# B and C of a Mamba mixer's opening in eight steps of a pair of tiles, with the first block's work between the steps

## What was changed

B and C are computed in eight steps of two tiles: first B and C of groups 0 to 3 through all four quarters of the tokens, then those of groups 4 to 7. The tiles after the convolution lie in a ring of two pairs (`bc_pair`) of their own, and the inputs of the taps in two of the four parts of `a_flat`; the other two parts and `wts` are free for the first block's first two chunks. The weights of the second pair of tiles are split into the buffers of the output weights (`wo`). Between the steps stand, on each engine's queue, parts of the first block's work: the split of its weights, its input products, its taps, its turn, and the scans of its first two chunks. The decays of the last two chunks are loaded after the last taps, and the last products are evicted by VectorE after the weighing of these chunks.

```diff
--- before.py
+++ after.py
...
-STORE_DECAYS = 1
...
-            bc_odd = early.enter_context(nc.sbuf_tensor("bc_odd", [P, BC_TILES, BLK], F32))
+            bc_pair = early.enter_context(nc.sbuf_tensor("bc_pair", [P, 2, 2, BLK], F32))
...
-        bc_c = [wts[:, :, :], bc_odd[:, :, :]]
+        def bc_raw_of(i2):
+            return bc_raw[:, 2 + i2, :]
+
+        wo_bc = [w[:, :, :].rearrange("p c d -> p (c d)").rearrange("p (i k n) -> p i k n", i=2, k=KD) for w in wo]
+
+        def bc_weights(part, i):
+            return w_grp[part][:, i, :, :] if i < 2 else wo_bc[part][:, i - 2, :, :]
...
-        def bc_tile(pe, q, i):
-            m = q * BC_TILES + i
+        def bc_tile(pe, s, i2):
+            j, q, m = s // NQ, s % NQ, 2 * s + i2
             if q == 0:
-                pe.wait_ge(bw_split, i + 1)
+                pe.wait_ge(bw_split, 2 * j + i2 + 1)
             pe.wait_ge(mid.xt_used, (q + 1) * QT)
-            if m >= 2:
+            if s >= BC_STEPS - 2:
+                pe.wait_ge(in_taken, 2 * (s - (BC_STEPS - 2)) + i2 + 1)
+            elif m >= 2:
...
-        def bc_products(pe, q, j):
-
-            m = q * 2 + j
-            pe.wait_ge(bc_silu, q * BC_TILES + 2 * j + 2)
+        def bc_step(pe, s):
+            bc_tile(pe, s, 0)
+            bc_tile(pe, s, 1)
+
+        def bc_products(pe, s):
+
+            pe.wait_ge(bc_silu, 2 * s + 2)
             pe.wait_ge(mid.xt_used, NT)
-            if m:
-                pe.wait_ge(g_out[0], 2 * m)
-                pe.wait_ge(g_out[1], 2 * m)
-                pe.wait_ge(b_out_sb, m)
+            if s:
+                pe.wait_ge(g_out[0], 2 * s)
+                pe.wait_ge(g_out[1], 2 * s)
+                pe.wait_ge(b_out_sb, s)
+            if s == BC_STEPS - 2:
+                pe.wait_ge(tok_ready, QT)
...
             if b.tb == 0:
                 pe.wait_ge(w_split, b.in_group(IN_TILES, i + 1))
-            if i in (ZA, ZB) or b.n == 1:
+            if b.first:
+                pe.wait_ge(bc_taken, 2 * (BC_STEPS - 3) + 1 + i)
+            elif i in (ZA, ZB):
                 pe.wait_ge(in_taken, b.count(IN_TILES, i - 1))
-            elif b.first:
-                pe.wait_ge(bc_taken, NQ * BC_TILES - 1 + i)
+            elif b.n == 1:
+                pe.wait_ge(bc_taken, 2 * BC_STEPS - 1 + i)
...
-        def bc_take(act, q, i):
-
-            m = q * BC_TILES + i
-            n = [0, 2, 1, 3][i]
+        def bc_take(act, s, i2):
+
+            j, q, m = s // NQ, s % NQ, 2 * s + i2
+            n = 2 * i2 + j
             act.wait_ge(bc_done, m + 1)
-            if q >= 2:
-                act.wait_ge(g_done, 2 * q - 3 + i // 2)
-                act.wait_ge(b_done, 2 * q - 3 + i // 2)
-                if i % 2:
-                    act.wait_ge(c_stored[i // 2], 16 * (q - 1))
-            if q:
-                act.wait_ge(bc_conv, m - BC_TILES + 1)
+            if s >= 2:
+                act.wait_ge(g_done, s - 1)
+                act.wait_ge(b_done, s - 1)
+                if i2:
+                    act.wait_ge(c_stored[s % 2], 16 * (s // 2))
+            if s:
+                act.wait_ge(bc_conv, m - 1)
             act.sem_inc(waited, 1)
-            src = banks[i % 2]
-            nc.scalar.copy(bc_raw[:, i, 0:PAD], bc_raw[:, i, BLK:BLK + PAD] if q % HALVES else no_steps[:]).then_inc(bc_kept, 1)
-            nc.scalar.activation(bc_c[q % 2][:, i, :], src[:], ACT.Identity, bias=parb[:, Q_LB, n:n + 1], scale=parb[:, Q_LM, n:n + 1])
+            src, raw = banks[i2], bc_raw_of(i2)
...
+            for s in range(NQ, BC_STEPS):
+                store_g(s - 1)
+                store_c(s)
+            sp.wait_ge(bc_conv, 2 * BC_STEPS)
+            load_a(sp, b, 2)
+            load_a(sp, b, 3)
             load_wo(sp, 0)
-            for j in range(2):
-                sp.wait_ge(g_stored[j], 2 * NQ * 16)
-                sp.wait_ge(b_stored[j], NQ * 16)
-                sp.wait_ge(c_stored[j], NQ * 16)
+            store_g(BC_STEPS - 1)
...
+            for s in range(1, BC_STEPS):
+                if s + 1 < BC_STEPS:
+                    bc_take(act, s + 1, 0)
+                bc_silu_part(act, s, 0)
+                g_evict(act, nc.scalar.copy, s - 1, 0)
+                if s + 1 < BC_STEPS:
+                    bc_take(act, s + 1, 1)
+                bc_silu_part(act, s, 1)
+                b_evict(act, s - 1)
+                if s == 1:
+                    act.wait_ge(da_ready, 1)
+                    nc.scalar.activation(sp_c, sp_b, ACT.Exp).then_inc(a_near, 1)
+                    nc.scalar.activation(sp_d, sp_b, ACT.Exp, scale=1.0 / 32).then_inc(a_far, 1)
+                    for n in range(5):
+                        act.wait_ge(a_far, n + 1)
+                        nc.scalar.activation(sp_d, sp_d, ACT.Square).then_inc(a_far, 1)
+                if s == 2:
+                    split_w_hi(act, b, XA)
+                    split_w_hi(act, b, XB)
+                    act.wait_ge(dt_turned, 1)
+                    nc.scalar.copy(dt_tok[:], banks[6][:]).then_inc(dt_tok_made, 1)
+                if s == 4:
+                    take_in(act, b, XA)
+                    take_in(act, b, XB)
+                    split_w_hi(act, b, ZA)
+                    split_w_hi(act, b, ZB)
+                if s == 5:
+                    silu_x(act, b, 0)
+                    silu_x(act, b, 1)
+                    take_in(act, b, ZA)
+                    take_in(act, b, ZB)
+                if s == 6:
+                    act.wait_ge(dt_tok_made, 1)
+                    for c in range(QT):
+                        tokens_x(act, b, c)
+            g_evict(act, nc.scalar.copy, BC_STEPS - 1, 0)
+            b_evict(act, BC_STEPS - 1)
...
-            for q in range(1, NQ):
-                for i in range(BC_TILES):
-                    convolve_bc(dve, st, q, i)
-                    if q == 1 and i == 1:
-                        decays()
-                    if i % 2 == 0:
-                        g_evict(dve, nc.vector.tensor_copy, q - 1, i // 2, 1)
-            split_w_lo(dve, b, XA)
-            split_w_lo(dve, b, XB)
-            split_w_lo(dve, b, ZA)
-            split_w_lo(dve, b, ZB)
-            convolve(dve, st, b, 0)
-            convolve(dve, st, b, 1)
-            g_evict(dve, nc.vector.tensor_copy, NQ - 1, 0, 1)
-
-            dve.wait_ge(g_done, 2 * NQ - 2)
-            dve.wait_ge(b_done, 2 * NQ - 2)
-            dve.wait_ge(c_stored[0], 16 * (NQ - 1))
-            dve.wait_ge(c_stored[1], 16 * (NQ - 1))
-            dve.wait_ge(ident4_made, GH)
-            scan_decay(dve, b, 0)
-            scan_decay(dve, b, 1)
-            decay_b(dve, b, 0)
-            weigh(dve, b, 0)
...
+            for s in range(2, BC_STEPS):
+                convolve_bc(dve, st, s, 0)
+                convolve_bc(dve, st, s, 1)
+                if s == 2:
+                    decays()
+                if s == 5:
+                    convolve(dve, st, b, 0)
+                g_evict(dve, nc.vector.tensor_copy, s - 1, 1)
+                if s == 3:
+                    split_w_lo(dve, b, XA)
+                    split_w_lo(dve, b, XB)
+                if s == 5:
+                    split_w_lo(dve, b, ZA)
+                    split_w_lo(dve, b, ZB)
+                    convolve(dve, st, b, 1)
+                if s == 6:
+                    dve.wait_ge(ident4_made, GH)
+                    scan_decay(dve, b, 0)
+                    scan_decay(dve, b, 1)
+                    decay_b(dve, b, 0)
+                    weigh(dve, b, 0)
             scan_decay(dve, b, 2)
             scan_decay(dve, b, 3)
             decay_b(dve, b, 1)
             weigh(dve, b, 1)
-            dve.wait_ge(g_stored[0], 2 * NQ * 16)
+            g_evict(dve, nc.vector.tensor_copy, BC_STEPS - 1, 1)
+            dve.wait_ge(g_out[1], 2 * BC_STEPS)
...
-            for q in range(1, NQ):
-                for i in range(BC_TILES):
-                    bc_tile(pe, q, i)
-                    if i % 2 == 0:
-                        bc_products(pe, q - 1, i // 2)
-            b = At(0, 0)
-            in_tile(pe, b, XA)
-            in_tile(pe, b, XB)
-            pe.wait_ge(dt_ready, 1)
-            for c in range(QT):
-                last = nc.tensor.transpose(banks[6][:, c * P:(c + 1) * P], sp_a[:, c * P:(c + 1) * P], ident[:])
-            last.then_inc(dt_turned, 1)
-            bc_products(pe, NQ - 1, 0)
-            in_tile(pe, b, ZA)
-            bc_products(pe, NQ - 1, 1)
-            in_tile(pe, b, ZB)
+            for s in range(BC_STEPS):
+                if s + 2 < BC_STEPS:
+                    bc_step(pe, s + 2)
+                bc_products(pe, s)
+                if s == 1:
+                    pe.wait_ge(dt_ready, 1)
+                    for c in range(QT):
+                        last = nc.tensor.transpose(banks[6][:, c * P:(c + 1) * P], sp_a[:, c * P:(c + 1) * P], ident[:])
+                    last.then_inc(dt_turned, 1)
+                if s == 3:
```

(138 more changed lines are left out.)

74 lines of the change are left out of this document (20 added, 54 removed).

## What the kernel has to compute

```
x = x + 0.5 * ffn(layernorm(x))
h = layernorm(x)
z, xBC, dt = split((h @ W_in + b_in) * mup)       # 2048 | 2048 + 2*8*32 | 32
xBC = silu(conv4_causal(xBC) + conv_b)
x, B, C = split(xBC)                              # 32 heads x 64 | 8 x 32 | 8 x 32
dt = softplus(dt + dt_bias);  a = exp(dt * -exp(A_log))
state[t] = a[t] * state[t-1] + dt[t] * x[t] (x) B[t]
y = state[t] . C[t] + D * x
y = rmsnorm_by_group(y * silu(z)) * norm_w
x = x + y @ W_out + b_out
x = x + 0.5 * ffn(layernorm(x))
```

## Baseline

| | |
|---|---|
| median of 3 runs | 1335.95 us (1335.3 to 1339.88) |
| the profiled execution's own time | 1335.63 us |
| its span in the profile, mean granted clock | 1333.6 us, 0.946 of full speed |
| busy over the span: TensorE (PE), VectorE (DVE), ScalarE (ACT), GpSimd (POOL) | 85%, 74%, 42%, 23% |
| TensorE busy, 290 to 310, 310 to 330, 330 to 350 us | 16.59, 9.22, 19.87 us |
| TensorE busy, 350 to 370, 370 to 390, 390 to 410 us | 14.74, 10.96, 19.38 us |
| VectorE busy, 290 to 310, 310 to 330, 330 to 350 us | 9.05, 17.04, 13.99 us |
| VectorE busy, 350 to 370, 370 to 390, 390 to 410 us | 11.88, 13.64, 15.15 us |
| TensorE busy, 430 to 450 us (blocks) | 20.00 us |
| granted clock, in the six stretches from 290 us | 0.97, 0.60, 1.00, 0.83, 0.83, 0.83 |

### One profiled run, no edit

One profiled execution on the slowest core, in us unless ns is written; L12 is line 12 of the kernel. 1 busy time (PEld: TensorE's weight loads), 2 busy tenths in 40 slices (PEclk: granted clock), 3 DMA queues, 4 the chain that ended last, 5 costly groups with the idle time before them and its releaser, 6 DMA issues.

```text
span 1333.6 us, 26523 instructions
## 1 busy us (share of the span) xinstructions
PE 1136.3 (85%) x7827; PEld 912.7 (68%) x7828; DVE 989.9 (74%) x1610; ACT 556.1 (42%) x1265; POOL 303.1 (23%) x276
## 2 busy tenths in 40 slices
PE   5758997385879999999999999999999997499970
PEld 5736786274657777778777777777777784378860
DVE  6663343886759998998989989989989997533436
ACT  2501111357645554554546454545555455111110
POOL 2034563120001111111111111111111122265640
PEclk9999999597879999999999999999999998699995
DMA  9559643857675333333432424333334325884439
GB/s 354 216 203 412 227 158 124 279 81 165 229 179 120 102 104 107 112 86 89 125 107 73 124 81 114 88 115 104 95 90 121 86 74 196 312 321 166 161 120 376
DMA packets 113935, 213.34 MB, mean 160 GB/s; under 512 B 13758, under 2 KB 41002, under 8 KB 109510
## 3 DMA queue, kind: packets, MB, share of 16 engines
q1 hardware_dynamic: 96688, 150.59, 36.3%
q0 software_dynamic: 16896, 61.88, 14.3%
q10 hardware_dynamic: 278, 0.10, 0.0%
HBM read 149.60 MB, written 62.91 MB: 159 GB/s over the span
## 4 chain that ended last, share of the span: by engine, by line
PE 50%; DVE 27%; issue 12%; DMA 4%; ACT 4%; DVEq 1%; POOL 1%; SPq 0%; ACTq 0%; POOLq 0%
PE bank L549 16%; PE bank L1088 9%; PE bank L1182 9%; DVE x_c L1386 6%; DVE xres L792 3%; DVE wts L1408 3%; PE bank L538 2%; DVE x_c L1469 2%; PE bank L1115 2%; DVE xres L1460 2%; PE bank L1051 2%; PE bank L1100 2%; PE bank L500 2%; PE bank L1145 2%; PE bank L421 1%
## 5 line engine op out<-in xcount | busy, mean ns | idle before, releaser
L1088 PE MATMUL bank<-xn_hi,w_hi 128*128 128x512 f32 x512 | 208.0, 406 | 4.7 <-DVE w_lo L1368 4.7
L1088 PE MATMUL bank<-xn_lo,w_hi 128*128 128x512 f32 x512 | 201.1, 393 | 0.0
L1088 PE MATMUL bank<-xn_hi,w_lo 128*128 128x512 f32 x512 | 200.7, 392 | 0.0
L770 DVE TENSOR_TENSOR mix_y_sb<-bank,mix_eb 128x512 f32<-128x512 f32 x78 | 53.9, 691 | 174.4 <-issue 93.0
L1182 PE MATMUL bank<-wo_hi,y_both 128*128 128x512 f32 x512 | 167.9, 398 | 2.4 <-DVE y_both L1382 1.4
L1408 DVE TENSOR_TENSOR_SCAN wts<-a_flat,ident 128x512 f32<-128x512 f32 x128 | 161.9, 1266 | 4.6 <-DMA a_flat<-a_rows 4.6
L600 ACT CAST mix_xg_T_hi<-bank 128x512 fp32r<-128x512 f32 x78 | 45.8, 587 | 260.6 <-PE bank L538 260.6
L1386 DVE SCALAR_TENSOR_TENSOR x_c<-x_raw,par,x_c 128x512 f32<-128x512 f32 x192 | 143.2, 760 | 10.7 <-DVE x_c L1386 0.9
L1518 POOL TENSOR_TENSOR c_ring<-c_ring,e_ring 128x512 f32<-128x512 f32 x32 | 55.7, 1740 | 360.2 <-DVE state L1450 182.6
L1524 POOL TENSOR_TENSOR rs_grp<-v_grp,minus_half 128x4 f32<-128x4 f32 x32 | 58.7, 1833 | 344.8 <-DVE v_grp L1437 344.8
L1088 PEld LDWEIGHTS bank<-xn_hi,w_hi 128*128 128x128 f32 x512 | 96.9, 189 | 30.0 <-DVE w_lo L1368 5.1
(11 more groups left out here) (268 smaller groups left out, 2167.8 us busy)
## 6 DMA issues: line engine op xcount, KB each, us to landing
a_flat<-a_rows SPq DMA_DIRECT2D x128, 256.0 KB, 3.7
w_raw<-in_L_attn_W_in_dram SPq DMA_DIRECT2D x36, 256.0 KB, 3.7
mix_w_raw<-in_L_ffn_expert_w_dram SPq DMA_DIRECT2D x8, 1024.0 KB, 11.6
xn_rows<-mix_xn SPq DMA_DIRECT2D x8, 1024.0 KB, 8.9
w_parts_hi<-mix_w_hi SPq DMA_DIRECT2D x8, 1024.0 KB, 19.8
w_parts_lo<-mix_w_lo SPq DMA_DIRECT2D x8, 1024.0 KB, 22.2
mix_w_raw<-pair_rows SPq DMA_DIRECT2D x8, 1024.0 KB, 10.2
g_rows<-g_stage SPq DMA_DIRECT2D x16, 512.0 KB, 2.9
```

The source lines that it names most:

```text
L1088: last = nc.tensor.matmul(banks[i % 2][:], w_grp[pw][:, i, k, :], xn[px][:, k, b.tb * BLK:(b.tb + 1) * BLK], start=(k == 0 and n == 0), st ...
```

## Timing with the edit

The kernel now needs 1.7% more time.

The changed kernel took 1357.42 us (median of 4 runs, 1356.32 to 1360.35) against 1335.62 us before: 21.8 us slower, a ratio of 1.017 (95% interval 1.0145 to 1.0195). Its profiled execution has a span of 1354.5 us against 1333.6.

The account below looks back on a forecast made before the run. It took the waits of the steps' tighter cycle to bound the opening: last tap at 375 to 382 us, then 24 us, put the second block's scan 1 to 8 us later, likeliest 5; 1335.95 + 5 = 1341 us, range 1325 to 1353.

Parts of the forecast that it names:

- a quarter of a chance for faster: Whole kernel: faster by over 0.5% at chance 0.24; within 0.5% 0.38, slower by over 0.5% 0.38.
- the ring: Steps of B and C: two pairs of tiles replace eight tiles, so takes wait for products two steps back; 9.1 us a step.
- the fixed chain behind the last tap: Last tap to second block's first scan: product store, last decay loads, two scans, weighing, eviction, store, load; 24 us.
- the last tap: End of the B and C taps in the mixer's opening: estimated at 375 to 382 us instead of 361.
- the blocks, said to run as before: Blocks behind the second block's first scan: run as before, so a scan 5 us later makes the kernel 5 us slower.
- the first block's input products: Opening, between the steps: said to wait in the steps' cycle too, with no price of their own.
- The price of a tile: TensorE in the steps: 2.76 us a tile, counted within the 9.1 us a step.
- The way to the other side: Opening: engines slip past each other, VectorE limits, last tap near 366, scan 8 us earlier; 1326 us; faster by over 0.5%: 0.24.
- Its idle time before: VectorE in the opening of the kernel before: idle some 30 us.

## Afterwards

### Why the prediction was wrong

The prediction had the kernel 5 us slower (1341 us, at most 1353) and left a quarter of a chance for faster; it is 21.8 us slower, at 1357.42. The direction was right, and so were the two mechanisms that it named, the ring and the fixed chain behind the last tap. Three terms of its sum were too small: the last tap came 8.8 us behind the middle of its range, the tail behind it was 3.1 us longer than estimated, and the blocks, said to run as before, took 4.4 us more. That is 16.3 of the 16.4 us that are missing from 1341. The largest of the three, the last tap, had the first block's input products in the cycle of the steps without a price of their own.

**The main cause, as measured: two parts of the change cost about 17 us each.** With a third pair of tiles in the ring and nothing else, the changed kernel took 1340.25 us: the ring of two costs 17.2 us. With the first block's input products, taps, turn and scans put back behind the steps, and with them the last loads, stores and evictions in the order of the kernel before, it took 1338.72 us: 18.7 us less. With both undone it took 1322.92 us, 10.1 below the kernel before (1333.02 beside it), so what is left of the change gains. The kernel before took 1335.62 us beside the changed kernel; by the ratios the two costs are 16.5 and 17.9 us, each good to some 4 us by the intervals.

The profiles show where the two costs stand. The place of the work costs 16.9 us at the second block's first scan (414.36 against 397.43), and 14.9 of them are there at the last tap, ahead of which only the place of the work differs. Of the ring's 17.2 us only 8.4 are there at that scan (414.36 against 405.95 with three pairs; 8.8 with the work behind the steps). The rest of it lies among the blocks, and how the ring comes to cost anything there isn't shown.

**The last tap: estimated at 375 to 382 us, measured at 387.31 (361.27 before).** The prediction priced a step's cycle at 9.1 us, from a take (ScalarE's copy of a tile out of its bank), silu, an eviction, a second take, a tile and the products. For a step that waits for no store that was near: with the first block's work behind the steps the last step took 9.5 us, and the one before it, with a store's 1.82 us in it, 13.2. In the changed kernel the first takes of steps 3 to 7 stood 10.9, 15.2, 16.3 and 16.3 us apart. These things were not in the 9.1:

- The first block's input products, the largest part. The prediction said that they wait in this cycle too, but gave no price for them. Twice, in steps 6 and 7, 24 of their matmuls stand on TensorE's queue ahead of the step's own 24: 7.30 and 7.32 us, then 5.44 for the step's own. Both 16.3 us are such steps; their taps, scans and splits were not tried apart from them.
- The stores of C. The second take of a step overwrites the C tile of two steps back, and waited for its store: 2.57 us at step 2 and 2.90 us at step 4.
- The price of a tile. It was taken at 2.76 us for 12 matmuls, from a stretch where TensorE was kept busy. Step 5's second tile, at 337.77 us, took 5.46. On TensorE's timeline its matmuls start 0.43 us apart, the lower of the two clocks (1.2 GHz), where those of the tile before it, from 331.83, start 0.23 apart. Ahead of the two tiles TensorE had waited 1.87 and 2.96 us for takes. The first block's products that follow run at the lower clock too, until 350.49 us. The granted clock of 330 to 350 us is 0.76 of full speed. The Trainium skill has the same two prices ("TensorE: Matmul & The Clock Gate", "Wait — 56ns, not 53.3ns?": 426.7 ns from start to start at 512 columns cold, 215.7 warm). By that page the trace agrees, 0.43 against 0.23 us. Yet this tile's clock did not set the last tap: in the kernel that differs only behind the last tap (VectorE's last eviction moved ahead of two scans) the same tile took 2.9 us at the higher clock, step 5's second take then waited 1.93 us for a store of C, and the last tap ended at 386.63, 0.7 us earlier.

**The tail from the last tap to the second block's first scan: estimated at 24 us, measured at 27.1.** Its order was right: the last tap ends at 387.31, and the loads of the last two decays enter the queue from 393.40, behind a store of products that had to be evicted first. The second of them takes 7.33 us; the scans follow at 400.11 and 401.75, the last eviction at 404.83, and TensorE, which needs a bank cleared behind that eviction, starts the first block's chunks at 407.14 after an idle 12.73 us.

**"The blocks behind run as before": 4.4 us of the span's 20.9 are behind that scan.** The first block's interval is 1.5 us longer (23.46 against 21.95), and one interval in four is 23.6 to 23.7 us instead of 23.3 in every kernel with a ring of two pairs. The code of the blocks is the same, and from the first block's mean square to the last one's the kernels vary by 9.0 us. Why that interval differs stays open.

**Where the expected gain went.** The change moves the first block's work ahead of the last tap, to shorten what lies behind it. By the profiles that gave 1.0 to 2.8 us. With VectorE's last eviction ahead of the last two scans in all of them, the tail was 24.0 us with two pairs (386.63 to 410.59) and 22.2 with three (382.01 to 404.23) with the work between the steps, and 25.0 with all of it behind them; with the eviction behind the scans, as the change has it, it was 27.1 and 25.1. The tail is a chain of taps, products, evictions, stores and loads, and in the orders with the work behind the steps the first block's products and taps run in its waits: VectorE is busy 15.43 us from 370 to 390 us there (three pairs), and 6.17 us from 390 to 410 in the changed kernel. Ahead of the last tap the same work stands in the way of the steps, since it shares their two banks and the queues of TensorE and ScalarE: the last tap came 17.2 us later with three pairs (380.81 against 363.59) and 14.9 with two (387.31 against 372.41). So the work was taken out of waits where it cost next to nothing and put where the steps wait for it.

**The tail of before was 36.6 us, and this is the part that gains.** Every kernel with the work behind the steps had 25.0. They split the first block's weights of x, and issue its small loads, between the steps. Before, the first input product waited for that split and started 0.65 us behind the last tap, and a store of products, issued behind small loads and four loads of decays in the same queue, took 7.37 us:

```profile
361.92 0.80 PE L1088 MATMUL bank<-xn_hi,w_hi 128*128 128x512 f32 x1 [4.69 <-DVE w_lo L1368]
380.17 7.37 DMA g_rows<-g_stage
```

With the work behind the steps and two pairs, the first input product starts 5.1 us ahead of the last tap (367.27 and 372.41). How much of the 11.6 us each of the two gives was not tried alone. The two early loads of decays don't give any: with three pairs, the work behind the steps and these loads put back behind the last taps the kernel took 1317.24 us, ratio 0.9881 against 0.9926, with the tail still at 25.0. They delayed the stores of products that follow in the queue (VectorE's wait for one was 5.86 us with them and 2.07 without), and with them the next eviction. The Trainium skill says that each DMA engine consumes the descriptors of one ring in ring order ("DMA: Bandwidth & Descriptors", "Queues, rings and completion order"); the two waits agree with it.

**The way to the other side, 1326 us with VectorE as the limit and its last tap near 366, did not come about.** VectorE waited 9.72 us for one load and 7.12 us for one set of products in the changed kernel; it is idle more, not less, than before. Its idle time before, put at some 30 us, was 39 us from 277 to 398.

**The eviction behind the scans is a side matter.** Moved ahead of them it gave 8.4 us with two pairs (1349.04; 5.9 by the ratios) and 2.4 with three (1337.83), which is not clear of noise; at the second block's scan itself it gave only 3.8 and 1.7.

### What to carry to other kernels

Before work is moved forward into gaps, ask what runs in the place that it leaves: here a tail of stores and loads was 1 to 3 us longer with that work in it than without, and work which ran in its waits was nearly free there. In a stage whose engines pass a few tiles round, count the ring by the longest chain that must end before a slot is free again, the store to DRAM among it; here one more pair, lent from a buffer that was idle at that time, was worth some 8 us in its stage, and as much again among the blocks for reasons that stay open. Give a price to every piece of work that is put into a cycle of waits, and price its matmuls at both clocks: 12 of them took 2.8 or 5.5 us in this stage. Keep loads that nobody needs yet out of the queue ahead of stores that hold a buffer.

### What the runs showed that was not expected

Two loads of 256 KB issued ahead of need cost 0.45% of the kernel (ratio 0.9926 with them, 0.9881 without, with intervals that overlap a little; 5.1 us at the second block's scan, 388.61 against 383.51), through the wait for a store of 512 KB behind them. And the costs of the ring and of the interleaving, which share engines, queues and banks, added within the noise: 15.8 and 17.2 us for the one, 17.3 and 18.7 for the other.
